# Local attention of a two-layer language model on one core: the two sums of the rotary embedding move from GpSimd to VectorE

### What is the reference?

```python
def rotate_half(x):
    x1, x2 = jnp.split(x, 2, axis=-1)
    return jnp.concatenate([-x2, x1], axis=-1)

def local_mha(x, ln_g, ln_b, w_qkv, w_lo):
    ...                                   # xn: x normalised, times ln_g, plus ln_b
    q, k, v = jnp.split(xn @ w_qkv.T, 3, axis=-1)      # then split by heads
    ...
    q = q * cos + rotate_half(q) * sin
    k = k * cos + rotate_half(k) * sin
    bq = win(q)                           # windows of W = 128 queries
    bk = look_around(win(k))              # each with the window before it
    bv = look_around(win(v))
    sim = jnp.einsum('bhnqd,bhnkd->bhnqk', bq, bk) * DIM_HEAD ** (-0.5)
    sim = jnp.where(allow[None, None], sim, NEG)
    attn = jax.nn.softmax(sim, axis=-1)
    out = jnp.einsum('bhnqk,bhnkd->bhnqd', attn, bv)
    out = out.transpose(0, 2, 1, 3).reshape(b, n, INNER)   # heads side by side
    return out @ w_lo.T
```

### Which lines change?

The waits and the two sums leave the GpSimd program. VectorE does them itself, in its own order, behind the products of the second half of q or k and ahead of whatever it had next. The semaphore `prod_ready` goes; the wait for the earlier unit's DMAs (`due`) stands ahead of the sums on VectorE now. The loop counters `unit` and `k` are those of `read` in the VectorE program.

```diff
             @block.gpsimd
             def _(pool):
...
-                for u in range(UNITS):
-                    for k in range(2):
-                        pool.wait_ge(prod_ready, 2 * u + k + 1)
-                        if u:
-                            pool.wait_ge(*due(u - 1))
-                        pr = prod[:, k]
-                        nc.gpsimd.tensor_tensor(rot[:, k, 0, :], pr[:, 0, :], pr[:, 1, :], ALU.subtract)
-                        nc.gpsimd.tensor_tensor(rot[:, k, 1, :], pr[:, 2, :], pr[:, 3, :], ALU.add).then_inc(rot_ready, 1)
 
             @block.vector
             def _(dve):
...
                             nc.vector.tensor_tensor(prod[:, k, c, :], ps, sin[:, k, :], ALU.mult).then_inc(ring_dve, 1)
                             if half == 1:
                                 dve.wait_ge(ring_dve, ring.nth[u])
-                                dve.sem_inc(prod_ready, 1)
+                                if unit:
+                                    dve.wait_ge(*due(unit - 1))
+                                nc.vector.tensor_tensor(rot[:, k, 0, :], prod[:, k, 0, :], prod[:, k, 1, :], ALU.subtract)
+                                nc.vector.tensor_tensor(rot[:, k, 1, :], prod[:, k, 2, :], prod[:, k, 3, :], ALU.add).then_inc(rot_ready, 1)
```

More of the change, by code:

```diff
@@ L980, in local_attention @@
         names = ("front_in", "turn_in", "mask_in", "wlo_in", "eps_ready", "mask_ready", "turns_ready", "h_in", "mv_ready", "sd_ready",
-                 "zn_ready", "ring_full", "ring_act", "ring_dve", "prod_ready", "rot_ready", "s_psum", "nm_ready", "e_ready",
+                 "zn_ready", "ring_full", "ring_act", "ring_dve", "rot_ready", "s_psum", "nm_ready", "e_ready",
                  "en_ready", "et_psum", "et_ready", "o_psum", "o_used", "y_ready", "dve_order")
         (front_in, turn_in, mask_in, wlo_in, eps_ready, mask_ready, turns_ready, h_in, mv_ready, sd_ready,
-         zn_ready, ring_full, ring_act, ring_dve, prod_ready, rot_ready, s_psum, nm_ready, e_ready,
+         zn_ready, ring_full, ring_act, ring_dve, rot_ready, s_psum, nm_ready, e_ready,
          en_ready, et_psum, et_ready, o_psum, o_used, y_ready, dve_order) = [s.sem(n + "_3") for n in names]
```

### What does the profiler show before the change?

One profiled execution on the slowest core, in us unless ns is written; L12 is line 12 of the kernel. 1 busy time (PEld: TensorE's weight loads), 2 busy tenths in 40 slices (PEclk: granted clock), 3 DMA queues, 4 the chain that ended last, 5 costly groups with the idle time before them and its releaser, 6 DMA issues. The chain is left out here.

```text
span 4298.5 us, 61812 instructions
## 1 busy us (share of the span) xinstructions
PE 3487.2 (81%) x23398; PEld 2321.1 (54%) x23398; DVE 1749.3 (41%) x4965; ACT 1670.4 (39%) x3923; POOL 357.6 (8%) x368
## 2 busy tenths in 40 slices
PE   2878787878999999979999999968888783498990
PEld 2656565655666666655655555535444451265660
DVE  2646464645666667724444444433122221000002
ACT  0525253535666665534554444432322221121220
POOL 3000000002111111100000000000000003200005
PEclk9888888888999999989999999989999896698995
DMA  6010101012112112130000000010000002222116
GB/s 214 9 39 9 39 9 39 2 56 68 49 50 50 49 50 50 46 111 15 13 23 24 24 25 24 19 56 13 17 20 10 30 10 66 67 81 81 40 50 166
DMA packets 159482, 194.80 MB, mean 45 GB/s; under 512 B 28073, under 2 KB 131532, under 8 KB 158064
## 3 DMA queue, kind: packets, MB, share of 16 engines
q1 hardware_dynamic: 151536, 176.31, 13.5%
q0 software_dynamic: 7680, 14.75, 1.3%
HBM read 98.16 MB, written 59.02 MB: 37 GB/s over the span
## 5 line engine op out<-in xcount | busy, mean ns | idle before, releaser
L1237 ACT ACTIVATE E<-sm,nm 128x256 f32<-128x256 f32 (+1 forms) x512 | 240.2, 472 | 279.6 <-DVE nm L1175 274.0
L2558 DVE TENSOR_TENSOR eo<-psO,b 128x256 f32<-128x256 f32 x64 | 27.2, 424 | 564.3 <-PE psO L2528 564.3
L1322 PE MATMUL psR<-zT,wqk 128*128 128x512 f32 x512 | 250.3, 613 | 0.1
L2517 PE MATMUL psA<-xT,w 128*128 128x512 f32 x512 | 228.1, 604 | 1.3 <-ACT xT L2539 1.3
L2528 PE MATMUL psO<-w,hT 128*128 128x256 f32 x1024 | 225.3, 381 | 1.6 <-ACT hT L2547 1.6
L2547 ACT ACTIVATE hT<-psA,b 128x512 f32<-128x512 f32 x128 | 88.0, 687 | 334.0 <-PE psA L2517 334.0
L545 ACT ACTIVATE E<-psA 128x1024 f32<-128x1024 f32 x176 | 179.7, 1023 | 91.6 <-PE psA L678 53.0
L2437 POOL DMA_INDIRECT disp_dram<-hx,put x64 | 62.9, 982 | 1810.9 <-DVE put L2415 1791.7
L2528 PEld LDWEIGHTS psO<-w,hT 128*128 128x128 f32 x1024 | 193.2, 190 | 30.8 <-ACT hT L2547 3.2
L1531 PE MATMUL psR<-uT,wkv 128*128 128x384 f32 x512 | 195.0, 505 | 0.8 <-ACT wkv L1691 0.8
L1175 DVE CUSTOM_DVE_ANT_0 sm<-psS,mask 128x256 f32<-128x256 f32 (+1 forms) x512 | 169.5, 387 | 44.7 <-PE psS L1339 27.4
(11 more groups left out here) (359 smaller groups left out, 7153.4 us busy)
## 6 DMA issues: line engine op xcount, KB each, us to landing
qk<-rot SPq DMA_DIRECT2D x512, 64.0 KB, 2.0
w<-ew_dram SPq DMA_DIRECT2D x16, 1024.0 KB, 9.4
h<-h_dram SPq DMA_DIRECT2D x24, 512.0 KB, 5.3
disp_dram<-blank SPq DMA_DIRECT2D x4, 2048.0 KB, 15.3
x<-x_dram SPq DMA_DIRECT2D x16, 512.0 KB, 4.3
xd<-disp_dram SPq DMA_DIRECT2D x8, 1024.0 KB, 5.5
eo_dram<-eo SPq DMA_DIRECT2D x8, 1024.0 KB, 6.7
h_dram<-h_emb SPq DMA_DIRECT2D x8, 512.0 KB, 5.7
```

Source lines behind the costliest of these rows:

```text
L1237: last = nc.scalar.activation(E[:, k, q, 2 * P - w:], sm[:, k, q, 2 * P - w:], ACT.Exp, bias=nm[:, k, q:q + 1], scale=-1.0, accum_out=rs[: ...
L1322: last = nc.tensor.matmul(ps, w, zT[:, b % 2, c, :], start=(c == 0), stop=(c == 1))
L2517: last = nc.tensor.matmul(psA[:, n % 4, :], w1[:, k % 2, c, P * n:P * n + P], xT[:, i % 2, c, :], start=(c == 0), stop=(c == 1))
```

### How long did it take before?

| what | value |
|---|---|
| profiled execution, its own time | 4300.37 us |
| its span in the profile | 4298.5 us |
| busy over the span: TensorE, VectorE, ScalarE, GpSimd | 81%, 41%, 39%, 8% |
| 1350 to 1500 us (inside local attention): TensorE, VectorE, ScalarE, GpSimd busy | 141.46, 94.55, 99.23, 29.38 us |
| 1650 to 1800 us: the same | 142.72, 116.38, 82.30, 27.58 us |
| granted TensorE clock in both stretches | 1.00 of full speed |
| sums on GpSimd, first and last start | 972.8 and 1813.6 us |

### What did the forecast say?

Local attention was taken as bound by TensorE, delayed through VectorE's later row minima and ScalarE's copies. The terms 30 + 20 - 2 gave +48 us, so 4342 us, range 4306 to 4364.

### What happened to the run time?

The edit cost 0.86% of the run time.

With the sums on VectorE the kernel takes 4332.63 us, the median of 5 runs (4323.31 to 4338.49), against 4295.62 us for the kernel before, run beside it: 37.0 us more, ratio 1.0086 with a 95% interval of 1.0069 to 1.0103, which is 30 to 44 us. The profiled execution took 4332.63 us, its span is 4330.4 us.

A forecast was written before the change was run, and what follows sets the result against it.

The forecast's parts named there:

- What bounds the stage: Local attention: TensorE bounds it, busy about 95%; the wait ending last is mostly for ScalarE's copies, 41 waits, 41.8 us.
- The price of the sums: VectorE, ahead of the minima of n = 1 and n = 2: q and k bring 1.2 us each.
- The 20 units in which the router's search is in its first part: Local attention, search's first part: each unit grows by about 1.5 us, 20 units, 30 us.
- the minima of n = 2 should come about 1.5 us later: VectorE, search's first part: delay left at these minima after a 1.00 us gap takes up most of one delay.
- One delay is taken up by the gap, the other stays: VectorE, search's first part: one gap of 1.00 us between the two places takes up most of one delay.
- The last ten units, in which VectorE is busiest: Search's second part: no gap, minima 2.4 us later, about 2 us stay in each of 10 units, 20 us.
- Given back: Waits for `qk`, 9.5 us in all: the shorter way of `rot` to its DMAs gives back say 2 us.
- Nothing outside the stage: Rest of the kernel: the prediction's sum has terms for local attention only, none for other stages.
- The other side: Local attention: TensorE's slack and the three-bank ring absorb the delays, only earlier `rot` counts, about 4281 us; chance of faster 0.07.

### Why was the prediction right, and which of its terms were off?

The main cause is VectorE's program order. The sums stand ahead of the row minima of steps n = 1 and n = 2, the exponentials on ScalarE wait for those minima, and the copies that TensorE waits for come behind the exponentials. With the same sums on the same engine but behind the minima, together with the wait for the products' completion, the kernel takes 4291.14 us (ratio 0.9998, 0.9988 to 1.0008), so all of the 37.0 us go by their place. With the old sums left on GpSimd and 1.2 us of other, unused work of VectorE at the place, it takes 4345.46 us.

- **What bounds the stage.** The prediction said that TensorE does, and that its wait for ScalarE's copies ends last. It held: that wait grew from 41.8 to 61.3 us between 1000 and 1800 us. TensorE's own wait for the minima, which the prediction had only as the start of the chain, grew as well, from 2.5 to 17.7 us. TensorE's idle time between the first minima of the first and of the last unit grew by 31.4 us, where the delays of the forecast came to 30 + 20 = 50 us.
- **The price of the sums.** It was put at 0.61 us for each sum, 1.2 us for a pair. The sums do start 0.61 us apart, but a pair delays the minima by 1.00 us (0.93 us from the last product's start to the minima before, 1.93 after). This is the first mistake in size.
- **The 20 units in which the router's search is in its first part: 1.5 us each, 30 us.** This is the term that was too large. It measured 20.7 us over the 20 units, and a plain unit, one of the shorter half of them, went from 26.3 to 27.3 us. Two delays of 1.00 us less the gap of 1.00 us leave 1.0 us. The step that was off is "the minima of n = 2 should come about 1.5 us later": it added two pairs of 1.2 us and took most of one delay off for the gap, without looking at how much of the sums the completion wait already there would cover.
- **One delay is taken up by the gap, the other stays.** It held, and can be told apart: with only the sums of q moved the plain unit kept its 26.3 us (4304.77 us, ratio 1.0027), with only those of k moved it had 27.3 us (4323.62 us, ratio 1.0078).
- **The last ten units, in which VectorE is busiest: 2 us each, 20 us.** The ones at full clock grew by 1.7 us, the ten together by 24.5 us. Only 14.9 us of these are idle time of TensorE, which is what the term was for; 9.6 us are longer matmuls, since in some of the units TensorE's clock fell to its lower level behind the new waits. The prediction had no term for that. In the profiled execution the whole stage's matmuls took 15.0 us longer for a granted clock of 0.97 in place of 0.99; with only the sums of k moved they took 785.10 us, 3.5 us longer than the 781.64 of before, so this part changes from kernel to kernel.
- **Given back: 2 us.** The waits for the transfers into `qk` fell by 8.0 us between 1000 and 1800 us. With the minima as late but `rot` made by GpSimd as before they fell by 3.4 us, so about 4.6 us go by the earlier `rot`; the unit lengths above have that in already. The first unit's scores came 2.7 us sooner on top. The sign was right and the size too small.
- **Nothing outside the stage.** The prediction had no term there. From the first minima of the last unit to the end the profiled kernel took 2468.6 us, where it had taken 2474.6. Of these 6.0 us, 5.6 are shorter busy time of TensorE for the same 10434 matmuls. It repeats: with the minima of n = 2 delayed, whatever delays them, this part took 2467.6 to 2469.0 us in four profiles, and in the three others 2473.4 to 2474.6. Why the matmuls of the later stages are faster then stays open.
- **The other side.** The slack that was to take the delays up, for 4281 us, exists only in part: it is the gap that the sums of q use. It also counted on some 10 waits for `qk` with 1.3 us to gain at each; there were 6 between 1000 and 1800 us, three of them of less than 0.3 us.

The measured sum of the profiled execution is 1.2 + 20.7 + 24.5 us in the units, less 2.7 us at the first scores and 6.0 us behind the stage, about 38 us; the medians say 37.0. (The part ahead of the stage, in which nothing was changed, was 5.8 us shorter in this profiled execution and is left out.) The mechanism was right, and part of the closeness of the number is luck: the idle time that the forecast was made of was 31 us and not 50, and 15 us of lost clock, which it had no term for, made up for much of that.

### What carries over to other kernels?

An operation moved to an engine with room can cost nothing or nearly its full time, by what stands behind it in that engine's program: put it behind the operation that feeds another engine, into the next wait, and not where its inputs happen to be ready. Here the same 128 sums cost 37 us ahead of the row minima; behind them, with the wait for the products' completion moved there too, the kernel was as fast as before. Count a moved operation's price from the start of the instruction before it to the start of the one behind it in the trace, with the waits between, as a completion wait that is already there hides part of it; and where TensorE bounds the stage, new waits can cost its clock in addition to their own length (15.0 us here, beside 31.4 us of idle time).

### What did the hardware show that was not expected?

Two operations of two SBUF operands each, one on GpSimd and one on VectorE at the same time, exclude each other. With every sum made by both engines, VectorE's 512-wide sum took 1.80 us in place of 0.69 and GpSimd's second 1.71 in place of 1.27, and the kernel 4510 us in place of 4294. VectorE operations with one operand in SBUF ran beside the same sums of GpSimd at their full speed (a maximum over 512 columns in 0.69 us, the row minima in 0.42 us). The kernel before never paid for this: all of its sums on GpSimd took 1.26 to 1.29 us, and what VectorE did beside them were minima and products, which take their other operand from PSUM.

TensorE's clock fell inside a stage in which the engine is busy for 90% of the time. After waits of 2.14 and 1.31 us in one unit the granted clock was 0.59 and 0.55 in two stretches of 4 us, and the output projection's eight matmuls took 3.78 us in place of 1.99; in the same unit before the change the waits were 0.41 and 1.31 us, and the clock stayed up. Behind the first five units the clock stayed up in every unit before the change, and fell in seven after it. From the first minima of the first unit to those of the last the busy time was 15.0 us longer, beside 31.4 us of new idle time.
